# Attention over experts: one shared accumulator bank serves the turned maxima before the attention output, and the output's steps are spread over the heads

## The chip, the cores and the metric

The kernel runs on one core of a Trainium2 chip. The metric is the device time of one execution in microseconds (us). Five engines work side by side and wait for each other on semaphores: TensorE (PE in the profile, its weight loads PEld), VectorE (DVE), ScalarE (ACT), GpSimd (POOL) and SyncE (SP), which here only issues DMAs.

## The reference, cut to what matters

The network has four layers, each an attention and a feed-forward part on `x` of shape 16 x 256 x 128. Two parts run through the function that is changed: the attention of layer 1 (16 heads of 8, 16 batches), and the last attentions, where layer 2's feed-forward is itself an attention per expert and is followed by layer 3's attention:

```python
for e in range(4):                                  # layer 2, per batch
    member = (top2 == e).any(-1)
    q, k, v = xg @ wq[e] + bq[e], xg @ wk[e] + bk[e], xg @ wv[e] + bv[e]   # 16 heads of 8
    att = softmax(where(validg, (q . k) * 0.5, -1e9))
    y = (att @ v) @ wo[e] + bo[e]
    out += w_tok * y
# layer 3: rotated q and k, softmax(q . k * scale) @ v, then out_w and out_b
```

## The kernel before, in words

`attention8` handles jobs: one job is one batch under one set of weights. Layer 1's call has 16 jobs. The call for layers 2 and 3 has 64 jobs (batch by expert), and then 16 late jobs for layer 3, which need two more projections (`qk2`) for the rotation and one more transposition of tokens (`n`).

A job's work is spread over several steps of a software pipeline. In the step `at`, the job `at+3` gets its queries and keys projected (`qk`, `qk2`), the job `at+1` gets its scores and their row maxima, the maxima of job `at` are turned into rows and stored under its queries, the first four heads of job `at` and the last twelve of job `at-1` get their shifted scores and exponentials, job `at-1` gets its products of probabilities and values (in four blocks of four heads, `prob_values`), and job `at-2` gets its output: transposed (`turn_output`, kind `o`), divided by the denominators on VectorE (`normalise`), transposed back (`turn_y`, kind `y`), projected (`project_out`, kind `out`), and added to `x` on VectorE (`add_output`).

Every engine runs its own list of instructions in program order. In the step function of each engine a loop `u` over the 16 heads is written out, and the other work hangs on it at fixed values of `u`. For TensorE, `score_pair(s, u)` issues four matmuls (two of the plain scores of head `u` into `psS`, two of the shifted scores into `psT`); below it is called pair u. Three `psS` banks and three `psT` banks go round: pair u waits until VectorE has read the maxima of pair u-3 (`max_done`) and ScalarE has written the exponentials of pair u-3 (`exp_done`). Pair 12 is the first of a job to use the turned maxima, and waits for `maxrow_ready`, the landing of two DMAs that SP issues (line 521) once the maxima are copied out of the accumulator.

All other products of TensorE share one accumulator bank (`MISC_BANKS` is 1). The list `plan.misc_uses` gives the order in which the kinds use it within a step. `fill` makes TensorE wait until the previous kind has been taken out of the bank, and `wait_full` makes the taking engine wait until it is filled:

```python
plan.misc_uses = [("qk", 3), ("qk2", 3), ("o", -2), ("m", 0), ("y", -2), ("out", -2), ("v", 0), ("n", 5)]
```

ScalarE takes `qk` (`copy_qk`, line 744), `m` (`copy_max`, line 772), `y` (`copy_yT`, line 784), `v` and `n`; VectorE takes `o` (`normalise`, lines 840 and 842) and `out` (`add_output`, lines 855 and 859). ScalarE also copies the products of probabilities and values in two halves (`copy_oT`, line 760). POOL splits the maxima into two parts (`split_max`, lines 992 to 1002), then the projected queries and keys into three (`split`). SP issues, in every step and in this order, the loading of the stacks (lines 543 to 551), the two rows of maxima (line 521), and the saving of the parts (lines 529 and 530).

Of the kernel before, what the change touches and what calls it, by code (L numbers as in the profile page):

```python
# [414 lines left out]
def attention8(nc, m, name, w, weights=1, masked=False, then=None):  # L415
# [7 lines left out]
    plan = Plan(jobs, weights, unroll, first, rounds=(early - (2 if then else 1) * LEAD - first) // unroll, drain=2, early=early)  # L423

    plan.misc_banks = MISC_BANKS
    plan.misc_uses = [("qk", 3), ("qk2", 3), ("o", -2), ("m", 0), ("y", -2), ("out", -2), ("v", 0), ("n", 5)]

    with ExitStack() as ctx:
        sem, sb, begin = stage(nc, m, ctx, name)
# [14 lines left out]
        y = sb("y", [P, 2, D])  # L444
# [29 lines left out]
        def of(s, off):  # L474

            return then if s.late(off) else w
# [5 lines left out]
        def shifted_head(u):  # L482

            return (-1, u + 4) if u < 12 else (0, u - 12)
# [81 lines left out]
        def _(pe):  # L566
# [125 lines left out]
            def step(s):  # L692
                for u in range(HEADS):
                    score_pair(s, u)
                    if u == 0 and s.has(3):
                        project_qk(s, "qk", of(s, 3).wq, of(s, 3).wk)
                    if u == 3 and s.has(3) and then and s.late(3):
                        project_qk(s, "qk2", then.wq2, then.wk2)
                    if u == 3 and s.has(-2):
                        turn_output(s)  # L700
                    if u == 3 and s.has(-1):
                        prob_values(s, 0)
                    if u == 4 and s.has(0):
                        turn_max(s)
                    if u == 6 and s.has(-1):
                        prob_values(s, 1)
                    if u == 6 and s.has(-2):
                        turn_y(s)
                    if u == 9 and s.has(-2):
                        project_out(s)  # L710
                    if u == 10 and s.has(-1):
                        prob_values(s, 2)
                    if u == 13 and s.has(0):
                        project_v(s)
                    if u == 14 and s.has(-1):
                        prob_values(s, 3)

                if then and s.has(5) and s.late(5):
                    turn_late(s)
                for g in groups_at.get(s.at, ()):  # L720
                    norm.turn(pe, g)
                if masked and s.at == -3:
                    route.project(pe)
                if masked and s.at == -2:
                    route.count(pe)
# [4 lines left out]
        @block.scalar  # L730
        def _(act):
            def copy_qk(s, kind, which):

                ps, taken = wait_full(act, s, kind, 3)
                late = then is not None and s.late(3)
                if which == 0 and s.known(3, 1):
                    if late and s.at + 3 > early:
                        act.wait_ge(turned_ready, 3 * s.batch(3))
                    else:
                        act.wait_ge(rest_ready, s.n(3))  # L740
                e = s.expert(3)
                for k in range(2):
                    bias = then.rot_bias[:, 2 * which + k:2 * which + k + 1] if late else (w.bq, w.bk)[k][:, e:e + 1]
                    c = act.activation(raw[:, which, k, :], ps[:, k * SEQ:(k + 1) * SEQ], ACT.Identity, bias=bias)  # L744
                c.then_inc(taken, 1)

            def exponential(s, u):
                off, h = shifted_head(u)
                if not s.has(off):
                    return  # L750
                act.wait_ge(shifted_ready, s.n(off, HEADS, h + 1))
                if h % 4 == 0 and s.known(off, 1):
                    act.wait_ge(pv_ready, s.n(off, 4, h // 4 - 3))
                act.activation(probs[:, h, :], psT[shifted_bank(s, u)[0]][:, :], ACT.Exp, scale=of(s, off).exp_scale).then_inc(exp_done, 1)  # L754

            def copy_oT(s, off, half):
                act.wait_ge(pv_ready, s.n(off, 4, 2 * half + 2))
                if s.known(off, 1):
                    wait_taken(act, s, "o", off - 1)
                act.activation(oT[:, half, :], psO[:, half, :], ACT.Copy).then_inc(oT_ready, 1)  # L760

            def late_roots(c):

                tiles = LATE_TILES[c]
                act.wait_ge(late_step, 12 * c + 7)
                act.activation(norm.small[:, 3, tiles], norm.small[:, 6, tiles], ACT.Sqrt).then_inc(late_root, 1)

            def copy_max(s):
                ps, taken = wait_full(act, s, "m", 0)
                if s.known(0, 1):  # L770
                    act.wait_ge(maxrow_ready, s.n(0, 32))
                act.activation(negmaxT[:, :], ps[0:2 * HEADS, 0:P].bitcast(BF16), ACT.Copy).then_inc(taken, 1)

            def write_values(s):
                ps, taken = wait_full(act, s, "v", 0)
                if s.known(0, 2):
                    act.wait_ge(pv_ready, s.n(0, 4, -4))
                act.activation(heads_of(s.parity(0))[:, :, :, 0:HD], ps[:, 0:2 * D].rearrange("p (t h d) -> p t h d", t=2, d=HD), ACT.Copy).then_inc(taken, 1)  # L778

            def copy_yT(s):  # L780
                ps, taken = wait_full(act, s, "y", -2)
                if s.known(-2, 1):
                    wait_taken(act, s, "out", -3)
                act.activation(yT[:, :], ps[:, 0:SEQ], ACT.Copy).then_inc(taken, 1)

            def step(s):
                for u in range(HEADS):
                    if u == 1 and s.has(-2):
                        copy_oT(s, -2, 1)
                    if u == 1 and s.has(3):  # L790
                        copy_qk(s, "qk", 0)
                    if u == 4 and s.has(3) and then and s.late(3):
                        copy_qk(s, "qk2", 1)
                    if u == 6 and s.has(0):
                        copy_max(s)
                    if u == 7 and s.has(-1):
                        copy_oT(s, -1, 0)
                    if u == 7 and s.has(-2):
                        copy_yT(s)
                    exponential(s, u)  # L800
                    if u == 7 and then and s.at in STATS_AT:
                        late_roots(STATS_AT.index(s.at))
                    if u == 13 and s.has(0):
                        write_values(s)

                if s.at == -4:
                    norm.root(act)
                if then and s.has(5) and s.late(5):
                    ps, taken = wait_full(act, s, "n", 5)
                    act.activation(m.xT16[:, s.batch(5), :], ps[:, 0:SEQ], ACT.Copy).then_inc(taken, 1)  # L810
                for g in groups_at.get(s.at, ()):
                    norm.keep(act, g)
                if masked and s.at == -3:
                    route.keep_logits(act)
                if masked and s.at == -2:
                    route.keep_mask(act)

            pipeline(act, plan, step)
# [3 lines left out]
        def _(dve):  # L822
# [95 lines left out]
            def step(s):  # L918
                for u in range(HEADS):
                    if s.has(1):  # L920
                        maxima(s, u)
                    if then and s.at in STATS_AT:
                        late_statistics(STATS_AT.index(s.at), u)
                    if u == 12 and then and s.has(5) and s.late(5):
                        late_normalise(s)
                    if u == 2 and s.has(-2):
                        normalise(s)
                    if u == 10 and s.has(-2):
                        add_output(s)
                    if u == 15 and s.has(-2) and (s.late(-2) or s.expert(-2) == weights - 1):  # L930
                        output_stats(s)

                if s.at == -4:
                    norm.statistics(dve)
                if masked and s.at == -4:
                    for g in range(GROUPS):
                        norm.normalise(dve, g)
                    route.choose(dve)
                elif not masked:
                    for g in groups_at.get(s.at, ()):  # L940
                        norm.normalise(dve, g)
# [1171 lines left out]
```

## Time and profile before

| | us |
|---|---|
| median of 3 runs | 2329.5 (2324.12 to 2330.72) |
| the profiled execution | 2331.32 |
| its span, first to last instruction | 2329.6 |
| layer 1's attention, first to last line 840 | 630.0 to 813.0 |
| layers 2 and 3, first to last line 840 | 1121.6 to 2159.6 |
| busy: PE, DVE, ACT, POOL | 2085.3, 1814.9, 1460.6, 695.9 |

Line 840, the reciprocal in `normalise`, runs once in each step that has an output, 16 times in layer 1's stage and 80 times in the later one, so the distance from one to the next is the length of a step. In the profile a row of the timeline gives the start, the busy time, the engine, the line of the code, the operation, the tiles, and the count of merged instructions; what the engine waited for stands in brackets. A busy time of PE includes the passage through the array, so that the next group begins before the end shown.

### The profile page before, as it was taken

The page shows a single profiled execution, that of the slowest core. Times are in us where ns is not written, and L with a number is a line of the kernel's source. Part 1 is how long each engine was busy: PE and PEld are TensorE (multiplying, and loading weights), DVE is VectorE, ACT ScalarE, POOL GpSimd, SP SyncE. Part 2 cuts the span into 40 slices and gives each one's busy share as a digit, 9 for nine tenths or more (in the row PEclk, how much of TensorE's full clock was granted, in tenths as well). Part 3 has the DMA queues.
Part 4 walks back from the last instruction along what each step waited for, and adds up shares of the span by engine and source line. Part 5 has one row for each costly group of instructions (what it writes and reads, how often), then busy time and mean ns, then how long its engine had stood idle before and what let it go on. Part 6 is the DMA issues. An engine that isn't in the chain of part 4 may idle for free. (4 is left out here: it accounts for less than half of the span.)

```text
span 2329.6 us, 66565 instructions
## 1 busy us (share of the span) xinstructions
PE 2085.3 (90%) x21573; PEld 1237.6 (53%) x21573; DVE 1814.9 (78%) x4556; ACT 1460.6 (63%) x3730; POOL 695.9 (30%) x1221
## 2 busy tenths in 40 slices
PE   5999999987899887756999999999999888888798
PEld 4777777755355454542545555555555444444355
DVE  7878877755689647986889998899999877776564
ACT  3565555632488723322878888888888777777331
POOL 2111111100343101322434434434433355552110
PEclk9999999998799988776999999999999999999899
DMA  5000000000434100003343443444344333331000
GB/s 164 2 2 2 2 2 2 2 1 15 137 124 128 40 1 1 1 0 97 121 129 124 129 131 124 128 132 131 128 129 132 113 98 111 98 102 53 1 19 19
DMA packets 198398, 167.48 MB, mean 72 GB/s; under 512 B 15445, under 2 KB 178198, under 8 KB 198198
## 3 DMA queue, kind: packets, MB, share of 16 engines
q1 hardware_dynamic: 198198, 164.90, 22.4%
q8 instruction: 114, 1.87, 0.3%
q14 instruction: 86, 0.70, 0.1%
HBM read 85.42 MB, written 77.63 MB: 70 GB/s over the span
## 5 line engine op out<-in xcount | busy, mean ns | idle before, releaser
L831 DVE TENSOR_REDUCE a_rowmax<-a_psS 128x2 f32<-128x512 f32 x1536 | 964.1, 681 | 141.4 <-PE a_psS L596 137.0
L754 ACT ACTIVATE a_probs<-a_psT 128x512 f32<-128x512 f32 x1536 | 830.5, 601 | 228.9 <-PE a_psT L603 228.8
L596 PE MATMUL a_psS<-stackk,stackq 49*128 49x256 bf16 x3072 | 498.2, 278 | 46.6 <-DMA stackq<-a_negmaxT 14.2
L603 PE MATMUL a_psT<-stackq,stackk 51*128 51x256 bf16 x3072 | 481.9, 273 | 2.1 <-ACT a_probs L754 1.9
L645 PE MATMUL a_psO<-a_probs,values 128*32 128x256 f32 x6144 | 412.8, 386 | 1.4 <-ACT a_probs L754 1.4
L596 PEld LDWEIGHTS a_psS<-stackk,stackq 49*128 49x128 bf16 x3072 | 220.1, 95 | 296.8 <-DVE a_rowmax L831 116.5
L645 PEld LDWEIGHTS a_psO<-a_probs,values 128*32 128x32 f32 x6144 | 160.8, 109 | 144.8 <-issue 51.2
L1175 ACT ACTIVATE a_probs<-a_psS,a_negmax 128x256 f32<-128x256 f32 x256 | 121.1, 473 | 182.8 <-DVE a_negmax L1199 182.8
L603 PEld LDWEIGHTS a_psT<-stackq,stackk 51*128 51x128 bf16 x3072 | 216.9, 94 | 19.3 <-ACT a_probs L754 8.1
L1059 POOL TENSOR_TENSOR a_vr<-a_v,a_rsum 128x256 f32<-128x256 f32 x128 | 79.8, 623 | 392.3 <-DVE a_rsum L1260 371.9
L953 POOL COPY a_xcur<-xT 128x256 f32 (+1 forms) x80 | 31.7, 396 | 467.8 <-ACT values L778 371.7
L1197 DVE CUSTOM_DVE_ANT_0 a_psS<-a_psS,causal 128x256 f32<-128x256 f32 x256 | 114.4, 447 | 72.3 <-PE a_psS L1081 60.3
L982 POOL TENSOR_TENSOR a_parts<-a_rest,a_parts 128x512 bf16<-128x512 f32 x96 | 111.1, 1158 | 17.3 <-POOL a_parts L980 17.3
L992 POOL TENSOR_SCALAR a_negmax<-a_rowmax 128x16 bf16<-128x16 f32 x192 | 45.0, 252 | 232.2 <-DVE a_rowmax L831 180.4
L978 POOL TENSOR_TENSOR a_rest<-a_raw,a_parts 128x512 f32<-128x512 f32 x80 | 92.6, 1157 | 14.8 <-POOL a_parts L976 14.8
L1077 PE MATMUL a_psS<-a_qT,a_kT 64*128 64x256 f32 x512 | 90.5, 429 | 5.3 <-DVE a_qT L1208 2.9
L1177 ACT ACTIVATE a_probs<-a_psS,a_negmax 128x128 f32<-128x128 f32 x256 | 93.4, 365 | 0.0
L664 PE MATMUL a_shared<-identity,a_oT 128*128 128x128 f32 x384 | 62.2, 285 | 32.9 <-ACT a_raw L744 29.3
L1412 DVE TENSOR_TENSOR f_hidden<-f_silu,f_up 128x512 f32<-128x512 f32 x48 | 32.9, 685 | 73.5 <-ACT f_silu L1393 73.5
L1393 ACT ACTIVATE f_silu<-f_gate 128x512 f32<-128x512 f32 x48 | 28.7, 597 | 94.5 <-PE f_up L1365 94.5
L1091 PE MATMUL a_psQ<-xT,l_wq 128*64 128x256 f32 x512 | 84.0, 406 | 1.0 <-PEq L154 1.0
L1199 DVE CUSTOM_DVE_ANT_0 a_psS<-a_psS,causal 128x128 f32<-128x128 f32 x256 | 84.4, 330 | 0.0
(305 smaller groups left out, 3892.6 us busy)
## 6 DMA issues: line engine op xcount, KB each, us to landing
a_scratch<-a_parts SPq DMA_DIRECT2D x192, 192.0 KB, 2.4
stackq<-a_scratch SPq DMA_DIRECT2D x192, 192.0 KB
stackk<-a_scratch SPq DMA_DIRECT2D x192, 192.0 KB
a_scratch<-a_parts SPq DMA_DIRECT2D x192, 128.0 KB, 2.3
a_scratch<-a_parts SPq DMA_DIRECT2D x192, 64.0 KB, 1.9
stackq<-a_negmaxT SPq DMA_DIRECT2D x192, 8.0 KB
x<-in_x SPq DMA_DIRECT2D x4, 512.0 KB, 6.4
out<-x SPq DMA_DIRECT2D x8, 256.0 KB, 2.3
```

Of the source, the lines that this page charges most:

```text
L596: return pe.matmul(psS[score_bank(s, u)[0]][:, t * SEQ:(t + 1) * SEQ], stackq[r:r + MAX_ROW, b, pr, t * P:(t + 1) * P], stackk[r:r + MAX_R ...
L603: return pe.matmul(psT[shifted_bank(s, u)[0]][:, t * SEQ:(t + 1) * SEQ], stackk[r:r + ZERO_ROW, b, pr, t * P:(t + 1) * P], stackq[r:r + ZE ...
L645: mm = pe.matmul(psO[SLOT * j:SLOT * (j + 1), half, :], values[:, s.parity(-1), t, VALUE_AT + SLOT * (8 * i + 4 * half + j) - 9 * i:VALUE_ ...
L754: act.activation(probs[:, h, :], psT[shifted_bank(s, u)[0]][:, :], ACT.Exp, scale=of(s, off).exp_scale).then_inc(exp_done, 1)
L831: dve.tensor_reduce(rowmax[:, s.parity(1), u, :], psS[score_bank(s, u)[0]][:, :].rearrange("p (t k) -> p t k", t=2), AX_X, ALU.max).then_i ...
L978: pool.tensor_tensor(rest[:, :, :], whole, parts[:, :, 0, :], ALU.subtract).then_inc(rest_ready, 1)
L982: pool.tensor_tensor(parts[:, :, 2, :], rest[:, :, :], parts[:, :, 1, :], ALU.subtract).then_inc(parts_ready, 1)
L1077: pe.matmul(psS[a][h][:, 0:SEQ], kT[r, a, 0:P], qT[r, a, :], start=True, stop=True, tile_position=(64 * h, 0), skip_group_check=True)
L1175: act.activation(probs[:, a, h, 0:SEQ], psS[a][h][:, 0:SEQ], ACT.Exp, scale=-1.0, bias=negmax[:, a, 2 * h:2 * h + 1], accum_out=sums[:, a, ...
L1177: act.activation(probs[:, a, h, SEQ:384], psS[a][h][:, SEQ:384], ACT.Exp, scale=-1.0, bias=negmax[:, a, 2 * h + 1:2 * h + 2], accum_out=su ...
L1197: dve.tensor_tensor_reduce(out=psS[a][h][:, 0:SEQ], in0=psS[a][h][:, 0:SEQ], in1=m.causal[:, :], scale=-1.0, scalar=-NEG, op0=ALU.add, op1 ...
L1199: dve.tensor_tensor_reduce(out=psS[a][h][:, SEQ:384], in0=psS[a][h][:, SEQ:384], in1=m.causal[:, 0:P], scale=-1.0, scalar=-NEG, op0=ALU.ad ...
```

## The change

The kinds `m` and `o` change places in the order of the shared bank. On TensorE the first block of probabilities and values comes directly behind pair 3, then the maxima are turned (before: the output's transposes, then the block, and the maxima behind pair 4). The output's transposes move behind pair 5, the transposes back behind pair 8 (before 6), the projection behind pair 10 (before 9) and the third block behind pair 11 (before 10). ScalarE copies the maxima ahead of exponential 4 (before 6) and the transposed output ahead of exponential 9 (before 7). VectorE normalises behind maximum 4 (before 2) and adds the output behind maximum 11 (before 10). No instruction is added or removed.

```diff
-    plan.misc_uses = [("qk", 3), ("qk2", 3), ("o", -2), ("m", 0), ("y", -2), ("out", -2), ("v", 0), ("n", 5)]
+    plan.misc_uses = [("qk", 3), ("qk2", 3), ("m", 0), ("o", -2), ("y", -2), ("out", -2), ("v", 0), ("n", 5)]
...
-                    if u == 3 and s.has(-2):
-                        turn_output(s)
                     if u == 3 and s.has(-1):
                         prob_values(s, 0)
-                    if u == 4 and s.has(0):
+                    if u == 3 and s.has(0):
                         turn_max(s)
+                    if u == 5 and s.has(-2):
+                        turn_output(s)
                     if u == 6 and s.has(-1):
                         prob_values(s, 1)
-                    if u == 6 and s.has(-2):
+                    if u == 8 and s.has(-2):
                         turn_y(s)
-                    if u == 9 and s.has(-2):
+                    if u == 10 and s.has(-2):
                         project_out(s)
-                    if u == 10 and s.has(-1):
+                    if u == 11 and s.has(-1):
                         prob_values(s, 2)
...
-                    if u == 6 and s.has(0):
+                    if u == 4 and s.has(0):
                         copy_max(s)
...
-                    if u == 7 and s.has(-2):
+                    if u == 9 and s.has(-2):
                         copy_yT(s)
...
-                    if u == 2 and s.has(-2):
+                    if u == 4 and s.has(-2):
                         normalise(s)
-                    if u == 10 and s.has(-2):
+                    if u == 11 and s.has(-2):
                         add_output(s)
```

## Rows read from the trace of the kernel before

**Rows 1.** Windows view, 622 us of the expert stage: busy time per engine, granted clock.

```profile
1173.80:1796.00 622.20, 605.03 (x7465) 325.62 (x7464) 562.07 (x1026) 524.10 (x1154) 254.70 (x504) 1.00 0.40 129
```

**Rows 2.** Line 840, three stretches: count, durations in ns, first and last start.

```profile
L840 DVE RECIPROCAL a_rden<-a_shared x12: 347/357/359, 630.0 to 768.5; 128x32 f32<-128x32 f32 x12
L840 DVE RECIPROCAL a_rden<-a_shared x56: 356/357/359, 1121.6 to 1809.0; 128x32 f32<-128x32 f32 x56
L840 DVE RECIPROCAL a_rden<-a_shared x16: 356/357/359, 1869.1 to 2101.9; 128x32 f32<-128x32 f32 x16
```

**Rows 3.** Waits of PE from 600 to 2165 us: total us, times, longest.

```profile
PE a_shared L664 <- ACT a_raw L744: 29.3, 64, 1.1
...
PE a_psS L596 <- DMA stackq<-a_negmaxT: 14.2, 12, 3.1
```

**Rows 4.** Timeline of PE in and before one expert step.

```profile
1605.16 0.28 PE L596 MATMUL a_psS<-stackk,stackq 49*128 49x256 bf16 x1
...
1609.50 0.28 PE L596 MATMUL a_psS<-stackk,stackq 49*128 49x256 bf16 x1
...
1609.94 0.27 PE L596 MATMUL a_psS<-stackk,stackq 49*128 49x256 bf16 x1
...
1610.57 0.66 PE L664 MATMUL a_shared<-identity,a_oT 128*128 128x128 f32 x4 [0.25 <-ACT a_raw L744]
1611.16 1.07 PE L645 MATMUL a_psO<-a_probs,values 128*32 128x256 f32 x16
1612.16 0.28 PE L596 MATMUL a_psS<-stackk,stackq 49*128 49x256 bf16 x1
1612.48 0.28 PE L671 MATMUL a_shared<-identity_bf,a_negmax 128*32 128x128 bf16 x2
...
1614.24 0.44 PE L679 MATMUL a_shared<-identity,a_y 128*128 128x128 f32 x2
...
1617.82 0.28 PE L596 MATMUL a_psS<-stackk,stackq 49*128 49x256 bf16 x1
```

**Rows 5.** Timeline of ACT in the same stretch.

```profile
1605.62 1.57 ACT L754 ACTIVATE a_probs<-a_psT 128x512 f32<-128x512 f32 x3 [0.69 <-PE a_psT L603]
...
1610.05 0.47 ACT L744 ACTIVATE a_raw<-a_shared,l_bk 128x256 f32<-128x256 f32 x1
1610.41 1.57 ACT L754 ACTIVATE a_probs<-a_psT 128x512 f32<-128x512 f32 x3
...
1613.67 0.36 ACT L772 ACTIVATE a_negmaxT<-a_shared 32x256 bf16<-32x256 bf16 x1
...
1614.80 0.38 ACT L784 ACTIVATE a_yT<-a_shared 128x256 f32<-128x256 f32 x1
```

**Rows 6.** Timeline of DVE, the step and the start of the one before.

```profile
1599.15 0.36 DVE L840 RECIPROCAL a_rden<-a_shared 128x32 f32<-128x32 f32 x1
...
1609.92 1.29 DVE L831 TENSOR_REDUCE a_rowmax<-a_psS 128x2 f32<-128x512 f32 x2 [0.32 <-PE a_psS L596]
1611.35 0.36 DVE L840 RECIPROCAL a_rden<-a_shared 128x32 f32<-128x32 f32 x1
...
1612.09 2.47 DVE L831 TENSOR_REDUCE a_rowmax<-a_psS 128x2 f32<-128x512 f32 x4
```

**Rows 7.** Timeline of POOL and of SP's queue in the same step.

```profile
1610.60 0.29 POOL L1002 TENSOR_SCALAR a_negmax<-a_maxdif 128x32 bf16<-128x32 f32 x1 [0.20 <-POOL a_maxdif L999]
...
1611.72 0.62 SPq L551 DMA_DIRECT2D stackk<-mask_dram  x1
1614.27 1.34 SPq L521 DMA_DIRECT2D stackq<-a_negmaxT  x2
```

**Rows 8.** Timeline of PE and ACT in one late step.

```profile
1943.07 0.67 PE L582 MATMUL a_shared<-xT,l_wq 128*128 128x256 f32 x2 [0.26 <-ACT a_raw L744]
...
1944.25 0.87 ACT L744 ACTIVATE a_raw<-a_shared,l_rb 128x256 f32<-128x256 f32 x2
...
1945.26 0.63 PE L664 MATMUL a_shared<-identity,a_oT 128*128 128x128 f32 x4 [1.09 <-ACT a_raw L744]
```

## The prediction, made before the result was known

> **What bounds the kernel now.** I began with the windows view, because the change touches two stages only. In 622.2 us of expert steps PE is busy 605.0, DVE 562.1, ACT 524.1 and POOL 254.7, at the full granted clock of 1.00 (the 2.4 GHz level) [rows 1]. PE's busy time includes the passage through the array, so it shows only that PE has few long pauses; the pauses themselves are in the view of waits and in the timeline. The length of a step comes from line 840: 687.4 us for 55 steps of the expert stage, 12.50 on average; 138.5 us for 11 steps of layer 1, 12.59; 232.8 us for 15 late steps, 15.52 [rows 2]. An undisturbed expert step takes 12.20 (1599.15 to 1611.35) [rows 6]; the 0.30 above it on average are disturbances.
>
> The view of waits names two of TensorE's that the diff can reach: the output's transposes wait for ScalarE to empty the shared bank of queries and keys, 29.3 us in 64 waits, and pair 12 waits for the DMA of the turned maxima, 14.2 us in 12 waits [rows 3]. So the bound is TensorE's list in its written order, with short waits for ScalarE and for one DMA. The other engines have slack: that decides what a move can cost.
>
> **Pitches.** I count time from pair 1 of the step at 1609.50 [rows 4] as zero. Two pairs lie between 1609.50 and 1609.94: 0.22 a pair. A pair with other work behind it takes 0.32 (1612.16 to 1612.48): changing over costs 0.09 to 0.10. A group's pitch is its busy time less 0.07, as the output's transposes (0.66; the next begins 0.59 later) and the block of values (1.07; 1.00) show: so 0.21 for the maxima and 0.37 for the transposes back [rows 4]. An exponential has a pitch of 0.48 (three in 1.57, the last of 0.60), a copy of maxima 0.36, of the transposed output 0.38 [rows 5]; a maximum 0.60 (four in 2.47), and normalising takes 0.74 until the next maximum begins (1611.35 to 1612.09) [rows 6]. From a pair's start to its maximum are 0.42 (1609.50 to 1609.92), to its exponential 0.46 (1605.16 to 1605.62), and from the end of a copy (1610.05 + 0.47) to PE's start at 1610.57 are 0.05 [rows 4 to 6].
>
> **Before, replayed.** Pair 3 ends its turn at 0.44 + 0.32 = 0.76. The transposes begin at 1.07, so 0.31 is lost. Nothing else stalls an undisturbed step, so its pure work is 12.20 - 0.31 = 11.89.
>
> **After: the list of TensorE.** The same instructions run, but the runs of pairs are cut differently: before there are eight (15 and 0; 1 to 3; 4; 5 and 6; 7 to 9; 10; 11 to 13; 14), afterwards nine (15 and 0; 1 to 3; 4 and 5; 6; 7 and 8; 9 and 10; 11; 12 and 13; 14). One changeover more at 0.09 makes the pure work 11.98. The Trainium skill has a rule that speaks against the change here: its page "TensorEngine Tiling (Array Packing)", Tiling Modes, says that a change of tiling mode drains TensorE. The page "TensorE: Matmul & The Clock Gate", in Part 2, gives some 128 cycles for a drain, an estimate of 0.05 us; by it the 66 steps would lose 3.3 us instead of 66 x 0.09 = 6 and the forecast would be 2.7 us lower. The rows are a direct duration, so 0.09 stands.
>
> **After: the first wait goes.** The block of values takes 0.76 to 1.76, by when ScalarE's copy of the keys (ending at 1.02) has long emptied the bank. Its inputs are ready: the exponentials of the previous step and ScalarE's copy of the last half. The maxima are ready on POOL at 1.39 (1610.60 + 0.29) [rows 7], so they can be turned from 1.76 to 1.97. The 0.31 is gone.
>
> **After: two new waits.** Pairs 4 and 5 run to 2.51, and the output's transposes are next. They need the maxima out of the bank. ScalarE reaches `copy_max` only behind exponentials 1 to 3, which start at 0.91 behind the copies of queries and keys [rows 5]: 0.91 + 3 x 0.48 = 2.35, end 2.71, so the transposes begin at 2.76: a wait of 0.25. Queued behind them are pair 6, the second block and all that follows. They end at 2.76 + 0.66 = 3.42, and pair 6 starts at 3.35, the block at 3.67, pair 7 at 4.67, pair 8 at 4.89, the transposes back at 5.21, pair 9 at 5.58, pair 10 at 5.80 if nothing holds it.
>
> VectorE has finished maximum 4 at about 3.1 (pair 4 at 1.97 + 0.42 + 0.68) and waits for the output. Between the output's end and line 840 lie 0.12 in the step shown (1611.23 to 1611.35), where DVE itself was busy until 1611.21; while it idles I take 0.03, with 0.12 as the other bound. So it normalises from 3.45, maximum 5 begins at 4.19, 6 at 4.79, 7 at 5.39 and ends at 6.07. Pair 10 needs maximum 7 and begins at 6.12, 0.32 late. Before, these two operations ran under the first block.
>
> ScalarE now does `copy_yT` behind exponential 8. Exponential 7 needs pair 7: 4.67 + 0.46 = 5.13; 8 follows at 5.61, the copy at 6.09, ending at 6.47: the projection begins at 6.52. From pair 10 at 6.12 it could have begun at 6.44, so 0.08 more is lost. Before, the copy ended at 1615.18 and nobody waited.
>
> Behind the projection I find nothing late: the third block, now behind pair 11 at about 7.5, has had its exponentials since 5.7; `add_output` ends at about 9.0, and the value projection that needs it comes at about 9.1. That margin is thin, but what it would add is bounded by the 0.1 that is put into the range below. The step is 11.98 + 0.25 + 0.32 + 0.08 = 12.63. With the longer latencies, 0.14 for PE (late steps: 1944.25 + 0.87 to 1945.26 [rows 8]) and 0.12 for DVE, it is about 12.8; without any new wait 11.98.
>
> **After: the maxima arrive earlier.** They are copied by 2.71 instead of 4.53 (1613.67 + 0.36). SP is still issuing the stacks until 2.84 (1611.72 + 0.62) [rows 7], and its two DMAs then go out from about 3.0 to 4.3 instead of 4.8 to 6.1. Pair 12 comes at 6.52 + 0.66 (projection) + 0.32 + 1.00 = 8.5, where it was at 8.3 (1617.82 [rows 4]). So the landing has 4.2 us instead of 2.2, and most of pair 12's waits should go. They are 14.2 us in all [rows 3], but some lie at the starts of the two stages, where the copy is not what is late. Queued behind line 521 on SP is the saving of parts, which gets free earlier; nothing is made later.
>
> **Late steps.** Before, the output's transposes stand right behind the second projection, which starts at 1943.07 and ends its turn at about 1944.15, just ahead of ScalarE's copy of it at 1944.25; they begin at 1945.26, so 1.11 is lost [rows 8]. Afterwards the first block fills 1944.15 to 1945.15, and the maxima follow at 1945.17 (1945.12 + 0.05), 0.02 lost. `copy_max` stands directly behind the copy of `qk2` and is done at about 1945.9, when pairs 4 and 5 are through. So the 0.25 does not occur there; the 0.40 behind it and the 0.09 do. A late step gains 1.11 - 0.02 - 0.40 - 0.09 = 0.60.
>
> **The sum**, against the profiled execution (2331.3; its span 2329.6, and the median of the runs 2329.5, so 1.8 less). Expert steps: 55 x 12.63 = 694.7, and about 4 us of the 16.5 of disturbances (687.4 - 55 x 12.20) that I cannot put down to the maxima: 698.7 - 687.4 = +11. Layer 1: 11 x 12.63 = 138.9 against 138.5: 0. Late steps: 15 x -0.60 = -9. Some ten steps at the starts and ends, with one changeover each and partly the new waits: 0 to +3, taken as +1. Together +3; on the median's scale 2332.
>
> **The rivals.** A measurement of this kernel can tell about 0.3% from no change, 7 us: 2322.5 to 2336.5.
>
> *Even trade* (0.38): the new waits cost what the maxima's DMA and the late steps give back; 2332, its own range 2325 to 2339.
>
> *The maxima land no earlier* (0.20, slower): the two rows travel behind the stack loads, which SP issues just before, so that an earlier issue buys nothing. For it: pair 12 waited up to 3.1 us [rows 3], far beyond the issue. Against it: the saving and with it the stacks go out earlier too. It decides if the landing comes later than 8.5 after pair 1. Then up to 14 us stay that I removed: 2341 to 2346. The Trainium skill's page "DMA: Bandwidth & Descriptors", Queues, rings and completion order, says that descriptors are taken in ring order on each DMA engine, which would be this mechanism.
>
> *VectorE becomes the bound* (0.14, slower): with the longer latencies, normalising behind maximum 4 holds pairs 8 and 10 further; from about 0.1 on it sets the step. 66 x 0.15 = +10: 2342.
>
> *ScalarE keeps up* (0.20, faster): if the copies of maxima and output come earlier than replayed (the exponentials shifted forward by the smoother list), half of the 0.65 is not lost: 66 x -0.32 = -21: 2311. For it: ACT is busy only 524 of 622 us [rows 1].
>
> *The maxima are not turned earlier after all* (0.04): POOL's margin is 1.76 against 1.39, 0.37. If POOL gets later by more, the transposes wait for it and the time is about 2345.
>
> **How the numbers follow.** Faster takes the fourth case and the lower edge of the first, 0.25; slower the second, third and fifth, and the upper edge of the first, 0.37; the rest is 0.38. The range of 2312 to 2351 runs from half of the new waits missing to the two slower ones adding up partly (2332 + 10 + 9).
>
> **What would show it.** In the changed profile: the wait of line 664 on line 744 (29.3 us) almost gone and a wait of 664 on line 772 in its place, about 0.2 a step; line 686 waiting on 784, and pair 10 on DVE's maxima; undisturbed expert steps of 12.5 to 12.8; the wait on `a_negmaxT` below 5 us; late steps near 14.9. Undisturbed expert steps at 12.2 or less, or a wait for the maxima that stays near 14 us, would prove me wrong, the one downward and the other upward.

## The result, and the profile after

The changed kernel takes 2349.93 us (median of 5 runs, 2346.89 to 2356.03), the kernel before beside it 2329.5: a ratio of 1.0099, 95% interval 1.0083 to 1.0116. It is slower by 20 us; the forecast was slower by 2.5, with 2332 and a range of 2312 to 2351.

The profiled execution has a span of 2349.4 us against 2329.6. Line 840 normalises once a step and marks the steps; these are the same three stretches as in [rows 2], layer 1, the experts and the late steps:

```profile
L840 DVE RECIPROCAL a_rden<-a_shared x12: 356/358/360, 631.4 to 772.7; 128x32 f32<-128x32 f32 x12
L840 DVE RECIPROCAL a_rden<-a_shared x56: 356/358/359, 1126.5 to 1828.3; 128x32 f32<-128x32 f32 x56
L840 DVE RECIPROCAL a_rden<-a_shared x16: 356/358/359, 1887.7 to 2120.6; 128x32 f32<-128x32 f32 x16
```

The last start less the first gives the stage. Layer 1 takes 141.3 us for 11 steps (before 138.5: +2.8), the experts 701.8 for 55 (687.4: +14.4), the late stage 232.9 for 15 (232.8: +0.1). Between and around the stages lie +1.4 until the first step, +1.4 between layer 1 and the experts, and about -0.3 in the steps that begin and end stages and in the tail. Together these are the 19.8 by which the span grew.

An expert step is now 12.75 or 12.76, nearly every time. The waits of PE, over the stretch of [rows 3] with 25 us more at its end:

```profile
PE a_shared L664 <- ACT a_negmaxT L772: 16.1, 66, 0.3
PE a_shared L686 <- ACT a_yT L784: 8.2, 8, 2.8
...
PE a_psS L596 <- DMA stackq<-a_negmaxT: 5.9, 3, 2.9
```

The wait of the output's transposes (L664) for the copy of the keys, 29.3 us, is gone from the list. In its place the same instruction waits 66 times for the copy of the maxima. The wait of pair 12 for the DMA of the maxima fell from 14.2 to 5.9 us (in the expert stage from 7.6 us in 8 waits to none), and line 686, the projection, waits for `copy_yT`. These are waits that the prediction named; their sizes are the question. One expert step, PE's timeline; of line 596, its pairs 1, 4, 6, 8, 9 and 10 start at 1608.04, 1609.89, 1611.38, 1613.12, 1613.82 and 1614.31:

```profile
1608.04 0.28 PE L596 MATMUL a_psS<-stackk,stackq 49*128 49x256 bf16 x1
...
1608.79 1.07 PE L645 MATMUL a_psO<-a_probs,values 128*32 128x256 f32 x16
1609.68 0.28 PE L671 MATMUL a_shared<-identity_bf,a_negmax 128*32 128x128 bf16 x2
1609.89 0.28 PE L596 MATMUL a_psS<-stackk,stackq 49*128 49x256 bf16 x1
...
1610.79 0.66 PE L664 MATMUL a_shared<-identity,a_oT 128*128 128x128 f32 x4 [0.29 <-ACT a_negmaxT L772]
1611.38 0.28 PE L596 MATMUL a_psS<-stackk,stackq 49*128 49x256 bf16 x1
...
1611.70 1.07 PE L645 MATMUL a_psO<-a_probs,values 128*32 128x256 f32 x16
...
1613.12 0.28 PE L596 MATMUL a_psS<-stackk,stackq 49*128 49x256 bf16 x1
...
1613.44 0.44 PE L679 MATMUL a_shared<-identity,a_y 128*128 128x128 f32 x2
1613.82 0.28 PE L596 MATMUL a_psS<-stackk,stackq 49*128 49x256 bf16 x1
...
1614.31 0.28 PE L596 MATMUL a_psS<-stackk,stackq 49*128 49x256 bf16 x1
...
1614.70 0.27 PE L686 MATMUL a_shared<-l_bo_parts,ones_bf 128*128 128x256 bf16 x1
```

ACT and DVE in the same step:

```profile
1608.95 1.57 ACT L754 ACTIVATE a_probs<-a_psT 128x512 f32<-128x512 f32 x3
1610.38 0.36 ACT L772 ACTIVATE a_negmaxT<-a_shared 32x256 bf16<-32x256 bf16 x1
...
1614.15 0.40 ACT L784 ACTIVATE a_yT<-a_shared 128x256 f32<-128x256 f32 x1
```

```profile
1608.46 2.55 DVE L831 TENSOR_REDUCE a_rowmax<-a_psS 128x2 f32<-128x512 f32 x4 [0.32 <-PE a_psS L596]
1611.57 0.36 DVE L840 RECIPROCAL a_rden<-a_shared 128x32 f32<-128x32 f32 x1 [0.56 <-PE a_shared L664]
...
1612.31 4.26 DVE L831 TENSOR_REDUCE a_rowmax<-a_psS 128x2 f32<-128x512 f32 x7
```

Read as the prediction's replay, from pair 1: ScalarE has the maxima out of the bank at 2.70 (1610.38 + 0.36) and the transposes start at 2.75 (forecast 2.76). Pairs 4 and 5 would have been through at 2.39 (1609.89 + 0.54), so 0.36 is lost. VectorE, idle since 1611.01, normalises 0.12 after the transposes' end (1610.79 + 0.66 = 1611.45 to 1611.57). Pair 8 (5.08) waits for maximum 5 and loses 0.19; pair 10 (6.27) waits for maximum 7, which ends near 6.15 (1612.31 + 2 x 0.60 + 0.68), and loses 0.27; the projection starts at 6.66, 0.15 after the end of `copy_yT`, and loses 0.07. These losses sum to 0.89. Against that, the work itself is 0.11 shorter than forecast: the maxima follow the first block after 0.89 (1608.79 to 1609.68), where a pair followed it after 1.00 [rows 4]. 11.98 - 0.11 + 0.89 = 12.76 is the step that was measured.

A late step, PE and then ACT:

```profile
1946.34 1.07 PE L645 MATMUL a_psO<-a_probs,values 128*32 128x256 f32 x16
1947.51 0.27 PE L671 MATMUL a_shared<-identity_bf,a_negmax 128*32 128x128 bf16 x2
...
1948.33 0.63 PE L664 MATMUL a_shared<-identity,a_oT 128*128 128x128 f32 x4
...
1952.18 0.27 PE L686 MATMUL a_shared<-l_bo_parts,ones_bf 128*128 128x256 bf16 x1
```

```profile
1946.49 0.87 ACT L744 ACTIVATE a_raw<-a_shared,l_rb 128x256 f32<-128x256 f32 x2
...
1951.65 0.39 ACT L784 ACTIVATE a_yT<-a_shared 128x256 f32<-128x256 f32 x1
```

The block now covers most of ScalarE's copy, and the wait of 1.09 in [rows 8] is gone. The maxima start 0.15 after that copy's end, 1.17 behind the block's start, and the projection 0.14 after the end of `copy_yT`. An undisturbed late step takes 14.95; before it took 15.28.

### The profile page after: what moved, and what is told of

Its sections match the earlier page's. It is cut to its first block and busy times, and to the rows that moved or that the text cites. A ratio compares the mean times of both kernels' runs of the same rounds, so it can differ in the third digit from the quotient of the medians.

```text
span 2349.4 us, 66611 instructions
## 1 busy us (share of the span) xinstructions
PE 2113.7 (90%) x21559; PEld 1230.8 (52%) x21573; DVE 1820.7 (77%) x4556; ACT 1468.7 (63%) x3730; POOL 698.3 (30%) x1221
## 5 line engine op out<-in xcount | busy, mean ns | idle before, releaser
L754 ACT ACTIVATE a_probs<-a_psT 128x512 f32<-128x512 f32 x1536 | 846.8, 601 | 192.6 <-PE a_psT L603 181.3
L596 PE MATMUL a_psS<-stackk,stackq 49*128 49x256 bf16 x3072 | 531.6, 279 | 40.5 <-DVE a_rowmax L831 7.1
L603 PE MATMUL a_psT<-stackq,stackk 51*128 51x256 bf16 x3072 | 518.1, 274 | 2.1 <-ACT a_probs L754 1.9
L596 PEld LDWEIGHTS a_psS<-stackk,stackq 49*128 49x128 bf16 x3072 | 203.6, 95 | 339.0 <-DVE a_rowmax L831 123.5
L603 PEld LDWEIGHTS a_psT<-stackq,stackk 51*128 51x128 bf16 x3072 | 200.1, 94 | 14.1 <-ACT a_probs L754 9.2
L760 ACT ACTIVATE a_oT<-a_psO 128x256 f32<-128x256 f32 x192 | 74.4, 387 | 45.2 <-PE a_psO L645 44.7
```

Of the source, the lines that this page charges most:

```text
L596: return pe.matmul(psS[score_bank(s, u)[0]][:, t * SEQ:(t + 1) * SEQ], stackq[r:r + MAX_ROW, b, pr, t * P:(t + 1) * P], stackk[r:r + MAX_R ...
L603: return pe.matmul(psT[shifted_bank(s, u)[0]][:, t * SEQ:(t + 1) * SEQ], stackk[r:r + ZERO_ROW, b, pr, t * P:(t + 1) * P], stackq[r:r + ZE ...
```

## The experiments

Theory A: the chain copy of the maxima, output's transposes, normalise, maxima 5 to 7, pairs 8 and 10, projection holds the expert step, and the earlier maxima by themselves are a gain. Theory B: VectorE's list would hold the step whatever the chain does. Theory C: TensorE's list has become longer by its changeovers. Each ratio is against runs of the kernel before on the same chip, with medians of 2324.2 to 2330.7; stage times are of one profiled execution each.

| run | us, median | ratio (95%) | 55 expert steps | 15 late steps |
|---|---|---|---|---|
| before | 2329.5 | 1 | 687.4 | 232.8 |
| changed | 2349.9 | 1.0099 (1.0083 to 1.0116) | 701.8 | 232.9 |
| copy of maxima early | 2336.6 | 1.0023 (1.0009 to 1.0038) | 688.5 | 231.6 |
| old slots | 2324.4 | 0.9972 (0.9954 to 0.9989) | 680.4 | 238.2 |
| both moves | 2309.4 | 0.9929 (0.9902 to 0.9955) | 669.1 | 238.2 |
| maxima only | 2315.2 | 0.9940 (0.9926 to 0.9955) | 676.0 | 230.6 |
| late block first | 2315.1 | 0.9958 (0.9940 to 0.9976) | 676.6 | 231.8 |
| roots later | 2345.7 (one run) | | 702.4 | 230.5 |
| rows first | 2386.0 | 1.0258 (1.0234 to 1.0281) | 680.0 | 295.6 |
| late block and rows first | 2382.3 | 1.0253 (1.0236 to 1.0270) | 678.2 | 296.6 |
| split slots | 2300.4 | 0.9878 (0.9852 to 0.9903) | 666.9 | 231.2 |

**1. Copy of the maxima early**: the changed kernel with `copy_max` one exponential earlier (in late steps where it was).

```diff
-    if u == 4 and s.has(0):
+    if u == (4 if s.has(3) and then and s.late(3) else 3) and s.has(0):
         copy_max(s)
```

> The changed kernel, with one move: ScalarE copies the turned maxima ahead of exponential 3 instead of 4 (in late steps it stays behind the copy of qk2). Theory A (the longer step is a chain: copy of the maxima, output transposes, normalising, maxima 5 to 7, pair 10): the transposes begin at about 2.47 after pair 1 instead of 2.75, everything behind them moves along, and an expert step falls from 12.75 to about 12.47: about 2349.9 - 66 x 0.28 = 2331 us. Theory B (VectorE sets the step by where normalising stands, whenever the output arrives): the step stays above 12.65, 2343 us or more. Theory C (TensorE's list itself got longer): the step stays at 12.75, 2350 us.

Three of four steps take 12.47, the fourth 12.58, and the time falls by 13.4 us. The one ScalarE slot is worth 0.28 of the 0.55 that the step had lost; B and C leave no room for that. The 2331 that were expected were missed by 5.6: layer 1's steps, mostly 12.58 to 12.66, gained little (140.7 for 11 steps in place of 141.3). The reason for that is not shown.

**2. Old slots**: the changed kernel, with the maxima ahead of the output, but everything behind the output back where it was.

```diff
-    if u == 8 and s.has(-2):       # turn_y
+    if u == 6 and s.has(-2):
-    if u == 10 and s.has(-2):      # project_out
+    if u == 9 and s.has(-2):
-    if u == 11 and s.has(-1):      # prob_values(s, 2)
+    if u == 10 and s.has(-1):
-    if u == 9 and s.has(-2):       # copy_yT
+    if u == 7 and s.has(-2):
-    if u == 11 and s.has(-2):      # add_output
+    if u == 10 and s.has(-2):
```

> The changed kernel, with the half of the change undone that spreads the output: transposes back behind pair 6, projection behind pair 9, third block behind pair 10, their copy ahead of exponential 7, the addition behind maximum 10; the maxima still go ahead of the output in the bank, the output's transposes still stand behind pair 5 and normalising behind maximum 4. Theory A: the projection then stands between pair 9 and pair 10 while VectorE catches up with maxima 5 to 7, and does not wait for the late copy; the wait of pair 10 and that of the projection go, about 0.2 comes before pair 9: an expert step of about 12.3, late steps 0.4 shorter, and the two steps with the square roots 2.5 to 3 shorter, 2308 to 2315 us. Theory B or C: the step stays above 12.6, about 2340 us or more.

The expert step is 12.25 to 12.37, as A expected, so spreading the later slots costs 0.4 to 0.5 us a step. The whole came out higher than the 2308 to 2315 that were expected: the undisturbed late step fell to 14.40, but the stage rose to 238.2. The timeline of one such late step, SP and then PE:

```profile
2013.70 0.56 SPq L546 DMA_DIRECT2D stackk<-stackk  x1
2014.46 1.32 SPq L521 DMA_DIRECT2D stackq<-a_negmaxT  x2
```

```profile
2020.65 0.37 PE L596 MATMUL a_psS<-stackk,stackq 49*128 49x256 bf16 x1 [2.41 <-issue]
2020.65 0.39 PE L603 MATMUL a_psT<-stackq,stackk 51*128 51x256 bf16 x1
2020.81 0.41 PE L596 MATMUL a_psS<-stackk,stackq 49*128 49x256 bf16 x1
...
2021.03 0.41 PE L596 MATMUL a_psS<-stackk,stackq 49*128 49x256 bf16 x1
```

The maxima were copied at 2012.65, but the five issues of the stacks stood ahead on SP, and the DMA's completion events put the second row's landing at 2020.56, 5.4 us after its issue; pair 12 starts 0.1 later. In 9 of the 15 late steps pair 12 starts 0.1 behind the landing like that. The view of waits calls this wait "issue", since it doesn't find the DMA. The matmuls of line 596 behind it follow each other after about 0.2, not 0.11. The windows view of the two stretches (duration, busy time by engine, granted clock, DMA share, GB/s) shows the clock at 0.50, its 1.2 GHz level, behind the idle time:

```profile
2014.00:2020.00 6.00, 4.23 (x59) 2.00 (x51) 4.96 (x9) 3.77 (x8) 4.36 (x5) 1.00 0.29 107
2020.60:2024.00 3.40, 3.35 (x24) 1.96 (x28) 2.40 (x5) 2.05 (x4) 0.00 (x0) 0.50 0.70 205
```

**3. Both moves**: edits 1 and 2 together.

> The changed kernel with the transposes of y, the output projection, the third value block, the copy of yT and the output addition back in their old slots, and ScalarE's copy of the maxima ahead of exponential 3 (in late steps 4). Theory A (the chain from the copy of the maxima through the output transposes and the normalisation holds the step): the two gains are on one chain and do not add fully: the expert step falls from 12.25-12.37 (old slots alone) by the .2 to .28 us of one exponential, to about 12.05, and the whole by 55 x .2 = 11 us against old slots alone (2324.4): about 2313, range 2304 to 2320. Theory B (with the old slots the step is already at the floor of VectorE's or TensorE's own list): the step stays at 12.25-12.35 and the time at 2322 to 2326.

Most expert steps are 11.96 to 12.16 and the stage 669.1, 18 us less than before; the two gains add almost fully, and VectorE's list fits into 12.0, so B falls. The late stage is again 238.2, of which the step with the square roots of run 6 is 20.4 (18.0 in run 2, whose order in late steps is the same); the mean granted clock over it was 0.76, against 0.91 there. The profiled execution, 2317.2 us, is the slowest of its runs.

**4. Maxima only**: the kernel before, with the maxima turned directly behind the first block and copied ahead of exponential 4; the output keeps its place ahead of the block.

```diff
-    if u == 4 and s.has(0):   # turn_max (TensorE)
+    if u == 3 and s.has(0):
-    if u == 6 and s.has(0):   # copy_max (ScalarE)
+    if u == 4 and s.has(0):
```

> The kernel before, with only the maxima moved: they are turned directly behind the first block (behind pair 3 and not pair 4) and copied ahead of exponential 4 instead of 6; the output still goes first in the bank. Theory A: the earlier maxima are the useful part of the change and the rest is its cost: one changeover less (12.1 for an undisturbed expert step instead of 12.2) and no more waits for the maxima's DMA, so the average expert step falls from 12.5 to about 12.1: 2300 to 2308 us. Rival (the DMA of the maxima lands no earlier, since it stands behind the stack loads): the average stays near 12.4 and the time at 2322 us or more.

12.16 to 12.19, every fourth step 12.47, and a late stage of 230.6: the gain is real, though smaller than expected, and it needs no other order of the shared bank. The wait for the copy of the keys stays:

```profile
PE a_shared L664 <- ACT a_raw L744: 29.0, 63, 1.1
```

So the gain of this run does not come from that wait. The undisturbed step is hardly shorter than before (12.20); what is gone from the expert stage, 11.4 us, are mostly the steps lengthened by maxima that land late (the 7.6 us of waits, and what follows them). Run 3, which has no such wait, is another 6.9 us shorter in this stage. It differs from this run by the other order of the bank and by a copy one exponential earlier; no run takes the two apart, but the other order does not stand in the way of a gain.

**5. Late block first**: run 4, and in late steps the first block ahead of the output's transposes, with all later slots old.

```diff
+    if u == 3 and s.has(-1) and late_of(s):
+        prob_values(s, 0)
     if u == 3 and s.has(-2):
         turn_output(s)
-    if u == 3 and s.has(-1):
+    if u == 3 and s.has(-1) and not late_of(s):
         prob_values(s, 0)
```

> The kernel of the run maxima only (before, with the transposes of the maxima directly behind the first value block), and in the late steps alone the first value block stands ahead of the output transposes. Theory A for late steps (there the output transposes hold up the value block behind the copy of the output, and nothing else is late): the late step falls from 15.23 to 14.3-14.6 us, 15 steps: -9 to -13, about 2303. Rival (maxima rows that land behind the stack loads take the gain back, as they did in the run with the old slots): base step 14.4 but several steps of 16 to 20 us, the late stage no shorter than in maxima only: 2313 to 2318.

Neither came: the undisturbed late step stayed at 15.23. PE's waits over the late stage show why:

```profile
PE a_shared L674 <- DVE a_y L847: 15.0, 15, 1.0
```

```profile
2037.70 0.27 PE L674 MATMUL a_shared<-identity_bf,a_negmax 128*32 128x128 bf16 x2 [1.00 <-DVE a_y L847]
```

Line 674 turns the maxima in this kernel, and line 847 is the end of the division (line 842 before) that takes the output out of the shared bank. In this order of the bank the maxima come directly after the output and need it emptied. In run 4 the block of 1.0 stood between the two and covered the division; now it stands ahead of both, and the maxima wait 1.0: the wait has moved by one link. To turn the output behind the block pays only if other work covers the division. In run 2 the maxima go into the bank ahead of the output, and pair 6 and the second block follow the output; the undisturbed late step there is 14.40.

**6. Roots later**: the changed kernel with `late_roots` behind exponential 9 in place of 7, in the two steps in which statistics are taken.

```diff
-    if u == 7 and then and s.at in STATS_AT:
+    if u == 9 and then and s.at in STATS_AT:
         late_roots(STATS_AT.index(s.at))
```

> The changed kernel, with one move: in the two steps that have them, ScalarE's square roots (with two table loads) come behind exponential 9 instead of 7, so behind the copy of the transposed output that was moved past them. If that copy behind the roots is what makes these two steps 17.6 and 20.6 us long, they fall by 2 to 3 us each and the time by about 5 us, to 2345; if the table loads cost the same wherever they stand, both steps stay within 1 us.

What it moves, in the changed kernel (ACT, then PE):

```profile
1982.60 1.28 ACT L766 ACT_TABLE_LOAD   x1
1983.90 0.20 ACT L766 ACTIVATE a_small<-a_small 128x4 f32<-128x4 f32 x1
1984.12 1.28 ACT L754 ACT_TABLE_LOAD   x1
...
1985.91 0.38 ACT L784 ACTIVATE a_yT<-a_shared 128x256 f32<-128x256 f32 x1
```

```profile
1986.43 0.37 PE L686 MATMUL a_shared<-l_bo_parts,ones_bf 128*128 128x256 bf16 x1 [2.82 <-ACT a_yT L784]
```

Two loads of function tables, 1.28 each, stand around a root of 0.20. Before, `copy_yT` came ahead of them; the change put it behind them, and the projection waited 2.82 here and 2.43 in the other step. With the roots later these waits are gone, and the two steps take 14.2 and 16.7 in place of 17.6 and 20.6. The mean granted clock of the two was 0.81 and 0.84 in the changed kernel and 1.00 in this run, so the gain is the wait and the slower TensorE behind it together; no run takes them apart. The time itself, one run, is hardly outside the changed kernel's 2346.9 to 2356.0.

**7. Rows first**: run 4, and where a late stack is loaded SP issues the rows of maxima ahead of the stack loads. **8. Late block and rows first**: with edit 5 as well.

```diff
-    if s.has(2):
+    rows_first = then is not None and s.has(2) and s.late(2)
+    if s.has(2) and not rows_first:
         stacks(s)
     if s.has(0):
         max_rows(s)
+    if rows_first:
+        stacks(s)
```

> The kernel of the run maxima only, and in the steps whose loaded stack is a late one SyncE issues the two rows of maxima ahead of the stack loads instead of behind them. If the rows land late because the stack loads stand ahead of them in the queue, they land about 1.9 us behind their second issue in these steps as in the expert steps, and pair 12 waits for none of them; the stack loads start some 3 us later, which their lead of more than one step hides: base step unchanged (15.23), the steps of 15.4 to 17.65 that waits for maxima made longer fall to 15.23, total 0 to -4: 2311 to 2315. Rival (whatever is issued then lands late, because saves and loads share the engines): landing times stay at 4 to 5 us, the time the same or, where the stacks are then late, above 2320.

> Both edits at once on the kernel of maxima only: in late steps the first value block ahead of the output transposes, and the rows of maxima issued ahead of the stack loads. If the late gain of the changed order is real and only the landing of the rows took it back, the late step is 14.3 to 14.6 us throughout: about 2300, range 2296 to 2306. If the stacks become late instead, 2312 or more.

The half about the rows is right: by the completion events in the last 18 steps they land 1.9 to 2.2 us behind the second issue, against 1.9 to 4.9 in run 4. The half about the stacks is wrong, and of run 8's two outcomes the second came (42 us in 13 such waits). SP now issues the stacks only when the maxima are there, and the next step's pair waits for the last of them. PE's waits in the late stage of run 7, and one of them:

```profile
PE a_psS L599 <- DMA stackk<-stackk: 41.0, 14, 4.0
```

```profile
1922.25 0.39 PE L599 MATMUL a_psS<-stackk,stackq 49*128 49x256 bf16 x1 [3.06 <-DMA stackk<-stackk]
```

The windows before and behind this wait's end show the granted clock:

```profile
1919.00:1922.20 3.20, 0.19 (x2) 0.00 (x0) 0.88 (x2) 0.76 (x2) 1.15 (x5) 0.90 0.71 220
1922.20:1925.60 3.40, 3.35 (x16) 1.90 (x18) 0.86 (x2) 1.58 (x4) 0.00 (x0) 0.50 0.17 50
```

The late stage grows by 65 us over run 4, more than the 41 of the waits: PE is idle up to the wait's end, and then 3.35 us of busy time pass at 0.50. Over the whole late stage the mean granted clock was 0.86, against 1.00 in run 4; an estimate from that is 83 us at 0.50, in which at most half is lost. So the lower clock is large enough for the other 24 us, but no run separates it. The stacks had no lead of a step to give away; SP's old order is the better of the two.

**9. Split slots**: run 3 in the expert steps, and in late steps the changed kernel's slots with the roots later.

```diff
+    def late_slots(s):
+        return then is not None and s.has(3) and s.late(3)
...
-    if u == 8 and s.has(-2):                              # turn_y
+    if u == (8 if late_slots(s) else 6) and s.has(-2):
...                                                        # and so for the six others
```

> The run both moves in the expert steps (old slots of y, the projection, the third value block, the copy of yT and the addition; copy of the maxima ahead of exponential 3), but in the late steps the slots of the changed kernel, with the square roots behind exponential 9. If late steps with the old slots lose by the rows of maxima alone, and not by anything that the expert steps hand on, the expert stage keeps its 669 us for 55 steps and the 15 late steps fall from 238.2 to the 230.5 of the run with the roots later: 2309.4 - 7.7 = about 2302, range 2297 to 2307. Rival (the gain of the expert steps is lost in the late ones whatever their slots are): late stage at 235 or more, 2306 to 2312.

```profile
L844 DVE RECIPROCAL a_rden<-a_shared x56: 357/358/359, 1118.9 to 1785.8; 128x32 f32<-128x32 f32 x56
L844 DVE RECIPROCAL a_rden<-a_shared x16: 357/358/359, 1840.0 to 2071.1; 128x32 f32<-128x32 f32 x16
```

(L844 is line 840 of the others.) Both stages came as expected: 666.9 and 231.1. With 2300.4 us it is the fastest of all, 28 us below the kernel before, though in 7 of 15 late steps pair 12 still starts 0.1 behind the landing.

## Why the prediction was wrong

The waits came where they were forecast; the sum (+3) missed the measured 19.8 by 17 us: some 9 in the late steps, 3 in the expert steps, 2.4 in layer 1 and the rest at the starts and ends. What failed is the price of the crossings from one engine to another, which the replay took at 0.03 to 0.05 where 0.12 to 0.15 were measured, and in the late steps two things besides: a move that was overlooked, and rows of maxima that land late. By its own steps:

- **The list of TensorE, 11.98: right in kind, 0.11 too long.** The maxima follow the block after 0.89 and not 1.00; both rows show a tile of 128*32, and a pair of another tile follows it after 1.00, so this looks like a changeover saved. Theory C fell with it. The Trainium skill's page "TensorEngine Tiling (Array Packing)", Tiling Modes, says that a change of tiling mode drains TensorE; this pair of rows agrees.
- **The first wait goes, and 0.25 behind the copy of the maxima comes: right.** The transposes start at 2.75 for 2.76; the loss is 0.36 because the shorter list reaches them 0.11 earlier.
- **The wait of pair 10, 0.32: mis-sized, and the step of the sum that failed for the experts.** The replay let VectorE start 0.03 and TensorE 0.05 after what they waited for, and named 0.12 and 0.14 as the other bound. The 0.03 had no row. In the changed step the links took 0.12 to 0.15: transposes to line 840 0.12, maximum 7 to pair 10 about 0.12, `copy_yT` to projection 0.15. Only the copy of the maxima to the transposes took 0.05, after PE had been idle for 0.29; what sets these times is not shown. Pair 8 was late as well, by 0.19, which the replay had at zero. The losses are 0.89 for 0.65, the step 12.755 for 12.63, close to the 12.8 that the prediction gave for the longer latencies but did not use: 55 x 0.125 = +6.9 in the experts, +1.4 in layer 1. The residue of 4 us of disturbances vanished, -3.7; layer 1 kept 1 us of them.
- **The maxima land earlier: right in the expert steps, wrong in the late ones.** In the expert step shown the second issue of the rows landed 7.1 after pair 1, and 8.2 before the change: 1.1 of the 1.8 by which it was issued earlier, and enough. In the late steps the mechanism of the rival *The maxima land no earlier* holds: of rows issued right behind the stack loads, most land 4.0 to 5.4 us after their issue, and run 7 shows the cause by issuing the rows ahead of the loads (1.9 to 2.2). The Trainium skill's page "DMA: Bandwidth & Descriptors", Queues, rings and completion order, has descriptors taken in ring order on each DMA engine, and the 1.9 against 5.4 us agree.
- **The late gain of 0.60 a step: mis-sized, and incomplete.** The undisturbed step fell from 15.28 to 14.95, by 0.33: the wait of 1.11 went as forecast, but the maxima start 1.17 behind the block's start (forecast 1.02), the transposes wait 0.08 (forecast 0) and the projection 0.20 (forecast 0.08), by the same longer links. So a step gained 0.27 less, and 15 x 0.27 = 4 us. Missed altogether was the move of `copy_yT` past `late_roots`: in one step of the stage 20.59 against 17.70 where 0.33 was to be gained, 3.2 us (and 17.57 against 14.53 in a step of the change-over between the stages, where other gains hid it); run 6 gave it back. Of the lower clock that is part of it the prediction had nothing. The rest, about 2, goes with the steps that wait for the rows: pair 12's waits that the view calls "issue" are 3.4 us in this stage, 1.3 before. Forecast -9, measured +0.1.
- **The starts, +1 forecast**: +1.4 before the first step and +1.4 between the layers were measured; no run took them apart, and their cause stays open.

The rival in which VectorE becomes the bound had the latencies right and the bound wrong: VectorE has room for a step of 12.0 (run 3), and is late only because its normalisation stands behind a late link of the chain. ScalarE did not keep up on its own (2311); moved by one exponential, in run 1, its copy gives back half of what the step had lost. The chances do not add up either: the five cases make 0.96, and the three that "slower" takes make 0.38, more than its 0.37.

## What to carry to other kernels

When work is reordered on one engine, replay the chain that crosses engines and charge each crossing with a price read from a row of the same kind, here 0.12 to 0.15 us; where no row has it, let the range hold the dearer one. A link that has no slack in the replay, as pair 8 had none, is late by all of the error. Move one link at a time: here the useful edit was turning and copying the maxima early, and spreading the steps behind it gave the gain back. And list what a moved instruction passes on its own engine in every step, the rare ones too.

## What the runs showed of the hardware

- A function-table change around one square root holds ScalarE for 2.8 us (1.28 + 0.20 + 1.28). The Trainium skill's page "ScalarE: Activation LUTs" has this rule: What ACT_TABLE_LOAD costs gives about 1.28 us for a load and 2.66 for a whole switch with a drain, and the next section, Table sets: the hidden batching unit, has exp and sqrt in different sets. The rows agree with the 1.28 and with two loads; 2.66 for each switch does not show, since both switches and the root together took 2.8. A prediction that had looked for the rows of line 766 could have priced the move.
- The rows of maxima, 8 KB an issue, landed 1.9 to 2.2 us after the second issue when they were issued ahead of the stack loads (run 7). Issued just behind four loads of 192 KB and the one small DMA of a late stack, most took 4.0 to 5.4 in the changed kernel, and up to 5.8 in run 2.
- Behind PE's waits of 2.4 us (run 2) and 3.1 us (run 7) the granted clock was 0.50, the 1.2 GHz level. A late stage with 41 us of such waits, at a mean granted clock of 0.86, was 65 us longer than one without them at 1.00.
